# Attention with value blocks grouped two at a time ahead of every second pair of query steps

**Trace summary.** How to read it: one execution, slowest core, us unless ns; L and a number is a source line. 1 busy time by engine, 2 the same in 40 slices (tenths; PEclk the granted TensorE clock), 3 DMA queues, 4 the chain that set the end, 5 groups by cost and what they waited for, 6 DMA issues and landing times. The chain is left out here.

```text
span 2191.3 us, 95992 instructions
## 1 busy us (share of the span) xinstructions
PE 2093.7 (96%) x41952; PEld 1003.6 (46%) x41968; DVE 1712.2 (78%) x2219; ACT 1109.0 (51%) x2095; POOL 1028.2 (47%) x1339
## 2 busy tenths in 40 slices
PE   7995999999999999999999999999997499999998
PEld 4562333333333333333333333333333266666665
DVE  5774888888888888888888888888885577777775
ACT  3563555555555555555555555555553244444444
POOL 2332666666666666666666666666662000000000
PEclk9997999999999999999999999999999699999999
DMA  5778121232322323123221232212100422222320
GB/s 156 233 238 175 23 51 24 47 48 39 53 24 48 47 38 54 24 48 47 39 53 24 48 48 41 51 24 48 24 14 15 144 68 82 82 82 78 84 86 32
DMA packets 313227, 141.48 MB, mean 65 GB/s; under 512 B 213764, under 2 KB 298372, under 8 KB 312756
## 3 DMA queue, kind: packets, MB, share of 16 engines
q1 hardware_dynamic: 294676, 118.47, 26.3%
q10 hardware_dynamic: 18208, 17.68, 2.7%
HBM read 91.44 MB, written 44.66 MB: 62 GB/s over the span
## 5 line engine op out<-in xcount | busy, mean ns | idle before, releaser
L780 PE MATMUL s_ps<-e_shift,stat_e 128*32 128x512 f16 x12288 | 848.8, 382 | 3.0 <-POOL stat_e L684 3.0
L746 DVE TENSOR_REDUCE neg_max<-s_ps 128x2 f32<-128x1024 f32 x512 | 627.1, 1225 | 246.7 <-PE s_ps L796 246.2
L680 POOL TENSOR_TENSOR stat_k<-q_rep,mask_b 128x128 f16<-128x128 f16 x1024 | 479.0, 499 | 512.4 <-PE s_ps L796 506.6
L712 ACT ACTIVATE probs<-s_ps,shift 128x512 f32<-128x512 f32 x1024 | 647.5, 683 | 48.6 <-ACT shift L708 1.5
L752 DVE STREAM_TRANSPOSE pt<-probs 128x1024 f32<-128x1024 f32 x513 | 633.2, 1234 | 0.0
L684 POOL TENSOR_TENSOR stat_e<-q_shift,mask_r 128x1024 f16<-128x1024 f16 x256 | 484.8, 1894 | 0.0
L780 PEld LDWEIGHTS s_ps<-e_shift,stat_e 128*32 128x32 f16 x12288 | 281.4, 96 | 438.5 <-issue 201.0
L812 PE MATMUL o_ps<-pt,vq 32*32 32x256 f32 x16992 | 393.9, 388 | 26.1 <-DVE pt L741 22.4
L708 ACT ACTIVATE shift<-neg_max 128x2 f32<-128x2 f32 x512 | 104.2, 204 | 617.0 <-DVE neg_max L746 617.0
L780 PE MATMUL s_ps<-k_rep,stat_k 128*32 128x512 f16 x4096 | 398.4, 379 | 0.0
L1049 POOL TENSOR_TENSOR rstd<-vare,half 128x4 f32<-128x4 f32 x16 | 16.1, 1006 | 427.9 <-DVE vare L1091 427.9
(11 more groups left out here) (156 smaller groups left out, 1853.2 us busy)
## 6 DMA issues: line engine op xcount, KB each, us to landing
k_rep<-qk_scratch SPq DMA_DIRECT2D x62, 256.0 KB, 5.2
qk_scratch<-qk SPq DMA_DIRECT2D x96, 128.0 KB
x_in<-in_x SPq DMA_DIRECT2D x19, 512.0 KB, 6.0
o_scratch<-o_acc SPq DMA_DIRECT2D x68, 128.0 KB, 3.6
v_scratch<-v_sb SPq DMA_DIRECT2D x16, 512.0 KB
vq<-v_scratch SPq DMA_DIRECT2D x64, 128.0 KB, 4.4
inv<-inv_scratch SPq DMA_DIRECT2D x32, 256.0 KB
pv<-o_scratch SPq DMA_DIRECT2D x32, 256.0 KB
```

The source lines that it names most:

```text
L680: last_ = nc.gpsimd.tensor_tensor(stat_k[:, slot, u], q, m, ALU.mult)
L712: nc.scalar.activation(probs[:, pp, u * T:(u + 1) * T], s_ps[:, pp, u], ACT.Exp, bias=shift[:, pp, u:u + 1], scale=SOFT).then_inc(exp_done, 1)
L746: nc.vector.tensor_reduce(neg_max[:, pp], s_ps[:, pp], AX.X, ALU.max, negate=True)\
L780: last_ = nc.tensor.matmul(s_ps[32 * g:32 * g + 32, half, u], stat(g), moving(g), start=start, stop=stop, skip_group_check=True)
```

**Old kernel.**

| What | Value |
|---|---|
| time, median of 3 runs | 2193.97 us (2193.88 to 2195.0) |
| profiled execution: time, span | 2193.11 us, 2191.3 us |
| PE busy in the span | 2093.7 us (96%) |
| PE, DVE, ACT, POOL busy between 1000 and 1100 us (attention) | 100.00, 83.72, 53.33, 65.22 us |
| granted TensorE clock between 1000 and 1100 us | 1.00 |
| DVE row maximum, transpose (mean of one) | 1225 ns, 1234 ns |
| period of a pair of steps (between starts of value blocks) | 2.85 us |

**Computes.**

```python
Q = (x @ Wq + bq) ...; K = ...; V = ...            # (16, 16, 512, 16) each
E = (rel_sinusoidal_enc(T, D) @ Wpos + bpos).reshape(2 * T - 1, H, dh)
scores_K = jnp.einsum('bhqd,bhkd->bhqk', Q, K)
scores_E = rel_to_abs(jnp.einsum('bhqd,rhd->bhqr', Q, E))
att = jax.nn.softmax((scores_K + scores_E) / np.sqrt(dh), axis=-1)
O = jnp.einsum('bhqk,bhkd->bhqd', att, V)
```

**Change tried.**

`LAG` becomes 4. Ahead of a pair with even number `i` two value blocks run in a row, ahead of a pair with odd number none. `values_begin` stands ahead of the blocks at `i == 4`.

```diff
-    LAG = 3
+    LAG = 4
...
                     for cp in range(NCH):
                         for i in range(PAIRS):
-                            if i < LAG:
-                                values(1 - hp, cp, NC - LAG + i)
-                            else:
-                                if i == LAG:
-                                    if cp:
-                                        pe.wait_ge(v_in[hp], 16 * G * (hh + 1))
-                                        alone(pe, passage_pe)
-                                    values_begin(hh * (2 * NCH) + (hp * NCH + cp))
-                                values(hp if cp else 1 - hp, 1 - cp, i - LAG)
+                            if i == LAG:
+                                if cp:
+                                    pe.wait_ge(v_in[hp], 16 * G * (hh + 1))
+                                    alone(pe, passage_pe)
+                                values_begin(hh * (2 * NCH) + (hp * NCH + cp))
+                            if i % 2 == 0:
+                                for c in (i - LAG, i - LAG + 1):
+                                    if i < LAG:
+                                        values(1 - hp, cp, NC + c)
+                                    else:
+                                        values(hp if cp else 1 - hp, 1 - cp, c)
                             sets = hh * (4 * NCH * SETS) + (hp * NCH * SETS + cp * SETS + i // 2 + 1) * 2
                             scores(hp, cp * CH + 2 * i, ...)
```

**Effect.** Slower: a run takes 1.2% more time than it did.

With the change the kernel takes 2220.48 us (median of 4 runs, 2216.37 to 2225.64) against 2194.29 us before (the three runs named with the profile before and a fourth, 2193.88 to 2195.0): a ratio of 1.012, 95% interval 1.0097 to 1.0144. That is 26 us slower, where 4 us were forecast and the range ended at 2212 us.

What follows compares the result with a forecast made beforehand. TensorE was taken to bound the attention stage; per couple 0.67 us saved less 0.70 us paid gave -0.03 us, about 8 us lost over 256 couples, less uncertainty. Forecast 2198 us, range 2176 to 2212.

Steps and rivals of the forecast that it cites:

- TensorE bounds the attention stage: Attention stage: TensorE busy 99.75 us or more of every 100 us; VectorE has 2.46 us of work per 2.85 us pair.
- Two pairs that meet without a block need 0.32 to 0.34 us, so a block taken away saves about 0.67 us: Between two pairs' score matmuls on TensorE: 1.00 us with a value block, 0.32 to 0.34 us without, saving about 0.67 us.
- Each further block in a row costs 0.70 us: Value blocks in a row after the last pair: three take 2.13 us, one 0.74 us, so each further one costs 0.70 us.
- The balance per couple: Per two pairs on TensorE: 0.67 us saved less 0.70 us for the block put behind another, -0.03 us.
- About 8 us are lost in 256 couples: Whole attention stage: the balance of -0.03 us per two pairs loses about 8 us over 256 couples, less what is uncertain.
- The uneven spacing of the pairs adds no waits: Odd pair's maximum starts some 2.6 us after the even pair's scores; its bank is free at about 4.8, wanted at 5.7 us.
- The other side: Direct meeting of two pairs costs only a wave, 0.22 us: each couple saves 0.08 us, 20 us in all, giving 2174 us.

**Why the prediction was wrong.**

Two successive pairs of query steps with their two value blocks are called a couple here. The main cause of the 26 us: a value block that directly follows a value block holds TensorE for 0.76 us, where taking a block out from between two pairs of scores gives back 0.66 us. That is 0.1 us in each of 256 couples, 22 to 24 us by the trace. With one block of each couple left out the kernel took 2023.7 us instead of 2220.48 us, 0.75 to 0.77 us per block; with the two blocks of a couple kept but other matmuls put between them it took 2193.98 and 2194.3 us, as before the change (2194.29 us).

Point by point:

- *TensorE bounds the attention stage.* Right: its matmuls waited for nothing between 800 and 1200 us, before or after.
- *Two pairs that meet without a block need 0.32 to 0.34 us, so a block taken away saves about 0.67 us.* Right: 0.34 us and 0.66 us. A wave, four matmuls side by side, takes 0.22 us (twelve take 0.65 us); the direct meeting still has a change of tile shape (from 64 rows by 32 columns to 128 by 32) and takes about 0.1 us more. On this the Trainium skill, TensorEngine Tiling (Array Packing), "Key Properties", says that a change of tiling mode drains TensorE; the trace agrees, with about 0.1 us beyond the wave's 0.22 us.
- *Each further block in a row costs 0.70 us.* This is the step that failed. It divided the two further blocks of a row of three, (2.13 - 0.74) / 2, and took the mean for the price of the second. The second costs 0.76 us and the third 0.63 us (one block shows 0.74 us, two 1.50, three 2.13, four 2.76 us). A couple has only a second one. The balance per couple was 0.66 - 0.76 = -0.10 us, not -0.03 us, so the loss was three times as large. The sign was right, but with little behind it: -0.03 us is hardly more than the room left in one of its terms (0.32 to 0.34 us for the direct meeting).
- *About 8 us are lost in 256 couples.* The forecast of 2198 us took only 4 of these 8 us, for the uncertainty of the terms. Even the whole 8 us would have been a third of what the couples cost.
- *The uneven spacing of the pairs adds no waits.* Right, and a run shows it: with pairs ending 2.2 and 3.5 us apart but no block behind a block the kernel took 2194.3 us.
- *The lag.* The prediction said nothing of it. By itself it can cost much: with a lag of four and one block ahead of every pair the kernel took 2269.32 us, because the last block of a chunk came one pair later and held up, through the copy of the sums on ScalarE, the exponentials of pair 1 and the scores of pair 3, 2.2 us per chunk. The couples bring that block back to its old place, so the changed kernel loses nothing there: a chunk takes 46.32 us, eight couples of 5.79 us and no more.
- *The other side: if a direct meeting cost only one wave, 0.22 us, the time would be 2174 us.* It cost 0.34 us.

The range also left out that the start of the attention moves by several us: the first value block started at 204.34 us before the change, at 210.78 us with it and between 205.28 and 215.68 us in its variants, and the four runs with the change spread over 9 us.

What makes the second block dear is only partly known. All 32 weight loads of a first block go out within 0.2 us, right behind the scores, while its matmuls are under way. On this the Trainium skill, TensorEngine Tiling (Array Packing), "Key Properties", says that different tiles can load weights and multiply in parallel; the first block shows that, the second only in part. Of the second block's loads only two go out in the next 0.5 us, and the others then follow some 17 ns apart from tile to tile, where it was 7 ns in the first block. Writing the second block to other addresses of the same PSUM bank (1.43 us for the two) and another order of the tiles (1.42 us) changed nothing. What the loads wait for was not found and stays open, and so does why a third block costs less than a second.

**What to carry to other kernels.**

Grouping equal work to save changes of mode pays only if the grouped work costs less next to its own kind than next to the other kind: set the price of the second item in the row against what taking it out of its old place gives back. Where a trace shows a row of several items, take the differences between rows of one, two and three, and not the mean. And when an item moves to a later step, look for what queues behind its completion on the other engines: a lag of one step more, without the grouping, cost 2.2 us per chunk.

**What the runs showed of the hardware.**

A block of 16 small f32 matmuls (32 in the trace) that comes right after matmuls of another tile shape holds TensorE for 0.66 us until the next work, which again has another shape. The same block behind its like adds 0.76 us. So a change of tile shape between two such blocks costs nothing here: with eight matmuls of another shape put between the blocks, and one change of shape more, the couple took 5.68 us instead of 5.80.
